# A deformable convolution's next pass prepared one row tile sooner

**Profiler page.** How to read it: one execution, slowest core, us unless ns; L and a number is a source line. 1 busy time by engine, 2 the same in 40 slices (tenths; PEclk the granted TensorE clock), 3 DMA queues, 4 the chain that set the end, 5 groups by cost and what they waited for, 6 DMA issues and landing times.

```text
span 541.5 us, 8813 instructions
## 1 busy us (share of the span) xinstructions
PE 454.5 (84%) x3036; PEld 193.0 (36%) x3046; DVE 345.9 (64%) x480; ACT 235.5 (43%) x455; POOL 48.8 (9%) x82
## 2 busy tenths in 40 slices
PE   0816869999999999998897869987999879987991
PEld 0410112222222222221222336555646454655771
DVE  6636958788778878880427674647566385647743
ACT  1400036677677767777432541074215612381211
POOL 4094400000000000120010130000010001000000
PEclk9985559999999999999999959999899889997997
DMA  7399900000000000000000000000000000000101
GB/s 283 78 207 221 192 11 2 1 2 1 1 0 1 0 1 0 1 2 1 1 0 2 0 1 1 1 1 1 1 2 1 1 1 1 1 2 2 40 1 43
DMA packets 8481, 15.04 MB, mean 28 GB/s; under 512 B 2763, under 2 KB 3083, under 8 KB 8446
## 3 DMA queue, kind: packets, MB, share of 16 engines
q10 hardware_dynamic: 3772, 7.32, 5.8%
q1 hardware_dynamic: 3762, 4.81, 3.4%
q0 software_dynamic: 912, 2.43, 2.0%
HBM read 10.23 MB, written 4.26 MB: 27 GB/s over the span
## 4 chain that ended last, share of the span: by engine, by line
PE 72%; DVE 10%; ACT 9%; DMA 5%; issue 4%; ACTq 0%; SPq 0%; DVEq 0%
PE ps L1251 14%; PE ps L1075 13%; PE ps L1175 11%; PE ps L1086 11%; PE ps L1067 9%; PE ps L1160 4%; DVE mx L723 3%; ACT arena L597 3%; DMA k_parts<-arena 3%; ACT arena L601 2%; PE ps L1048 2%; DVE arena L889 2%; ACT arena L571 2%; PE ps L1141 1%; PE ps L1183 1%
## 5 line engine op out<-in xcount | busy, mean ns | idle before, releaser
L723 DVE TENSOR_REDUCE mx<-ps 128x1 f32<-128x1024 f32 x128 | 152.8, 1222 | 46.5 <-PE ps L1067 45.3
L571 ACT ACTIVATE arena<-ps 128x512 f32<-128x512 f32 x256 | 139.1, 595 | 79.8 <-PE ps L1075 77.8
L1067 PE MATMUL ps<-arena 96*128 (+1 forms) x256 | 104.8, 428 | 16.2 <-DMA arena<-k_parts 12.5
L1075 PE MATMUL ps<-arena 98*128 (+1 forms) x256 | 98.5, 392 | 14.5 <-ACT arena L571 5.9
L1251 PE MATMUL ps<-arena 128*128 128x140 f32 (+9 forms) x576 | 85.8, 307 | 12.8 <-DVE arena L908 12.8
L1251 PEld LDWEIGHTS ps<-arena 128*128 128x128 f32 x576 | 74.0, 206 | 21.0 <-DVE arena L908 14.1
L587 ACT COPY arena<-ps 128x512 f32<-128x512 f32 x32 | 19.1, 596 | 137.7 <-PE ps L1175 137.7
L1175 PE MATMUL ps<-wdc_sb,flat 128*32 128x256 f32 x1024 | 67.5, 405 | 1.5 <-ACT arena L601 1.5
L1086 PE MATMUL ps<-arena 128*32 128x512 f32 x512 | 67.4, 604 | 0.0
L1075 PEld LDWEIGHTS ps<-arena 98*128 (+1 forms) x256 | 24.1, 97 | 118.0 <-ACT arena L571 59.8
L825 DVE COPY arena<-ps 128x512 f32<-128x512 f32 x32 | 22.1, 690 | 45.0 <-PE ps L1175 44.8
(11 more groups left out here) (121 smaller groups left out, 295.2 us busy)
## 6 DMA issues: line engine op xcount, KB each, us to landing
arena<-k_parts ACTq DMA_DIRECT2D x24, 128.0 KB, 6.5
arena<-q_parts SPq DMA_DIRECT2D x12, 128.0 KB, 4.3
k_parts<-arena ACTq DMA_DIRECT2D x6, 256.0 KB, 6.5
arena<-q_parts POOLq DMA_DIRECT2D x12, 128.0 KB, 6.4
wdc_sb<-in_w_dc ACTq DMA_DIRECT2D x1, 1024.0 KB
q_parts<-arena SPq DMA_DIRECT2D x3, 256.0 KB, 2.2
q_parts<-arena POOLq DMA_DIRECT2D x3, 256.0 KB, 5.9
coef_sb<-in_coef ACTq DMA_DIRECT2D x1, 578.2 KB, 8.5
```

What stands on the lines that cost most here:

```text
L571: nc.scalar.activation(probs[:, u % PBUF, :], ps[:, u % 2, :], ACT.Exp, scale=float(HD) ** -0.5).then_inc(probs_ready, 1)
L723: nc.vector.reduce_max(mx[:, i:i + 1], ps[:, buf:buf + 2, :], AX.XY).then_inc(max_taken, 1)
L1067: last = nc.tensor.matmul(ps[:, 2 + 2 * (i % 2) + keys, :], q_stack[0:STACK, head_cols(g, j, qt * 128, 128)], k_stack[0:STACK, head_cols(g ...
L1075: nc.tensor.matmul(ps[:, u % 2, :], k_stack[0:STACK + 2, head_cols(g, j, kt * 128, 128)], q_stack[0:STACK + 2, head_cols(g, j, half * HALF ...
```

**Starting point.**

| | before |
|---|---|
| device time, median of 3 | 549.14 us (548.56 to 549.16) |
| the profiled execution | 543.35 us, span 541.5 us |
| TensorE busy (matmul) | 454.5 us, 84% |
| VectorE busy | 345.9 us, 64% |
| ScalarE busy | 235.5 us, 43% |
| mean granted TensorE clock | 0.920 |
| chain that ended last, by engine | PE 72%, DVE 10%, ACT 9%, DMA 5% |

**Computes.**

```python
dy1, dx1 = build_offset(conv2d(x, w_tm1, b_tm1), conv2d(x, w_tr1, b_tr1))
out = deform_conv(x, dy1, dx1, w_dc1)
out = jax.nn.relu(group_norm(out, g1, be1, GROUPS))
...
py = hh - pad + dil * ki + dy
px = ww - pad + dil * kj + dx
sampled = bilinear_sample(x, py, px)
return jnp.einsum('nckhw,ock->nohw', sampled, w.reshape(w.shape[0], C, 9))
```

**Patch.** In the lists of `chunk`, the broadcasts `py` and `px` of the next pass come one row tile sooner (from tiles 4 to 7 to tiles 3 to 6), with the absolute values that ScalarE takes from them. The clips on VectorE also come one row tile sooner. The two `far` products go from tile 4 to tile 6, behind the last broadcast. The broadcasts wait for the offsets themselves, which the `far` products did ahead of them.

```diff
     if t + 1 < PASSES:
         n = t + 1
         items += {2: [("conv", n, 0), ("conv", n, 1)],
-                  4: [("far", n, 0), ("far", n, 1), ("py", n, 0)],
-                  5: [("px", n, 0), ("py", n, 1)],
-                  6: [("px", n, 1), ("py", n, 2), ("y", n, 0, 0), ("y", n, 0, 1)],
-                  7: [("px", n, 2), ("yc", n, 0), ("y", n, 1, 0), ("y", n, 1, 1)]}.get(r, [])
+                  3: [("py", n, 0)],
+                  4: [("px", n, 0), ("py", n, 1)],
+                  5: [("px", n, 1), ("py", n, 2)],
+                  6: [("px", n, 2), ("far", n, 0), ("far", n, 1), ("y", n, 0, 0), ("y", n, 0, 1)],
+                  7: [("yc", n, 0), ("y", n, 1, 0), ("y", n, 1, 1)]}.get(r, [])
...
-            CUTS = {5: (("py", 0),), 6: (("px", 0), ("py", 1)), 7: (("px", 1), ("py", 2), ("px", 2))}
+            CUTS = {4: (("py", 0),), 5: (("px", 0), ("py", 1)), 6: (("px", 1), ("py", 2)), 7: (("px", 2),)}
...
                     else:
+                        pe.wait_ge(offs_ready, 2 * t + 2)
                         mm = points(bank, item[2], kind == "px")
```

**Predicted.** TensorE was taken to pace the kernel where the change acts, standing still twice at each change of pass. A gain of 3.5 to 4.7 us, three times, gave 10 to 14, taken as 11: 538 us, between 531 and 546.

**Effect.** Change in run time: -2.9%.

The changed kernel takes 532.96 us (median of 4, 529.82 to 534.44) against 548.85 us (median of 4) for the kernel before: ratio 0.971, 95% interval 0.966 to 0.976, so 15.9 us less.

A forecast was written before the change was run, and what follows sets the result against it.

The forecast's parts named there:

- this wait: At the new pass's first row tile, TensorE's 2.84 us wait for the first sampling product shrinks by about 2 us, to 0.7.
- ScalarE's backlog: About 5 us a tile, not removed but moved to tiles 4 and 5, where two column products cover part of it.
- 1.4 us of stall left there: Ahead of the last broadcast, which also waits for a VectorE copy now behind ScalarE's accumulator copy: 1.4 us of stall.
- a fall of the clock behind it, 1.4 us: After the earlier stall the clock may fall again, costing 1.4 us and eating what the first accumulation gains.
- what the first accumulation gains: In the new pass's first accumulation, 0.9 to 2.1 us lie to gain, as the clock behind the shrunken stall should hold.
- 4.7 us a change: Of 6.8 us lying ahead of the new pass at each change, some 2 stay and 4.7 go.
- 3.5 to 4.7: Net gain in us at each change of pass, three times: 10 to 14 us, taken as 11.
- two waits for ScalarE, 1.35 and 1.17 us: In row tile 6's chunk, TensorE waits 1.35 and 1.17 us for banks ScalarE is still emptying with absolute values.
- a fall of the clock behind them, 1.4 us: In row tile 6, the 32 products behind the waits take 3.36 us in place of 1.93: 1.4 us.

**Why the prediction was right in direction and range, and where a term was mis-sized.**

The forecast was 538 us, from 531 to 546; the kernel took 533.0 against 548.9 before. The gain of 15.9 us is nearly one and a half times the 11 that were forecast.

**The main cause.** At each of the three changes of pass, VectorE clipped three tents (factors of the new pass's weights; 2.69 us) between its last copy and the new pass's first sampling product, and TensorE waited 2.84 to 3.38 us for that product. The change moves two of these clips one row tile sooner, to where VectorE waits for TensorE anyway. With only these two clips moved and nothing else, the kernel took 536.8 us against 547.8 before, and the three changes of pass took 110.6 us in place of 121.0: 10.4 of the 16.4 us, of which 6.0 are idle time of TensorE and 4.4 busy time at a higher clock. The forecast named this wait and put it at 0.7 us after; it measured 0.83, 0.83 and 1.37 us.

**The rest.** The other 6.0 us come with the broadcasts and absolute values one row tile sooner, and the first three clips with them. The broadcasts gained 3.9 us in these stretches with all clips left where they were (544.0 us in all). As forecast, ScalarE's backlog is moved and not removed, and two column products now stand ahead of a broadcast and cover part of it. The forecast had 1.4 us of stall left there, behind a VectorE copy; it measured 1.16, 1.48 and 1.15 us. The trace names that copy for the 1.48 us and nothing for the other two, yet the copy is not the cause: with the copy ahead of the accumulator's sums, the stretches took 104.3 us in place of 104.6, and waits of 1.35, 0.98 and 1.35 us stood in tile 6 instead, for ScalarE. What holds TensorE there is how long ScalarE needs for the absolute values.

**Why the two halves gain more together.** All clips sooner with the broadcasts as before gained only 4.6 us in time (542.4), though the end of the pass was as short as with the last two alone (38.7 and 39.1 us). VectorE works in its order: of the clips moved to tiles 4 and 5, two came before their absolute values were done, VectorE stood there 2.81 and 3.08 us, the copy behind the first was late, TensorE waited 2.84 us for its bank, and tiles 3 to 7 took 77.8 us in place of 71.6. With the broadcasts one tile sooner too, tiles 3 to 7 took 68.5 us. The forecast did not see this; its reckoning did not need it, as the change moves both. No run moved the broadcasts and the last two clips only, so whether the first three clips gain anything by being sooner is not shown. The Trainium skill ("PSUM — Partial Sum Buffer", Engine vs sequencer instructions) calls VectorE's queue a strict FIFO; the copy held up behind the 2.81 us wait agrees.

**The term that was mis-sized.** This is the clock. The forecast took the stall that stays ahead of the last broadcast to cost a fall of the clock behind it, 1.4 us, which would eat what the first accumulation gains. It did not: behind that wait of 1.48 us the accumulation took 2.41 us at a granted clock of 1.00, and the same behind the 1.16 and 1.15 us. In the three stretches TensorE's busy time for the same work fell by some 7.9 us (6.4 by the records, 1.5 for the missing ones), 2.6 a change, of which the forecast had counted 0.2 to 1.4. Most of it is the first accumulation of the new pass: 4.36, 3.21 and 4.42 us before, 2.38, 2.53 and 2.38 after, 4.7 us in all. The forecast's own terms held this: 4.7 us a change, with 0.9 to 2.1 for the accumulation and nothing or 1.4 off, make 4.2 to 6.8, yet it wrote 3.5 to 4.7; the measured 5.5 lies within them. It had also left out the 32 products behind the first accumulation: at the first and third changes they took 3.21 and 2.67 us before and 1.93 us after, but at the second 2.71 us before and 3.41 us after, 1.3 us in all and not sure each time. The Trainium skill ("TensorE: Matmul & The Clock Gate", HAM oscillation — how this bites in real kernels) describes this pattern for a kernel that waits for DMA: the waits of TensorE bring its clock down, and the work behind pays for it. Here the waits were for VectorE, and the accumulations behind them ran at granted clocks of 0.50 to 0.71 before.

**The waits came out near in part by luck.** The forecast read two waits for ScalarE, 1.35 and 1.17 us, and a fall of the clock behind them, 1.4 us, at the second change of pass, and counted them at all three. At the other two the second wait was 0.17 us and the products behind it took 1.07 and 1.07 us, with no loss. The waits it named summed to 14.6 us before and 6.8 after, so 7.7 went where it had 9.8 (three times 3.3). Waits of 0.2 to 0.4 us for banks, which it had not counted, gave another 0.9 or so. The total of 11 us was thus made of a wait counted too often, a fall of the clock in tile 6 counted three times that was there once, and a clock behind the new pass's wait that was left out.

**The move of the products for the limits** had no term in the forecast, and rightly: with them back in tile 4 the three stretches took 104.2 us against 104.6.

What stays open is how the 6.0 us that come with the broadcasts divide between waits and clock: with the missing records put back, some 2.5 us are waits and 3.5 clock, an estimate from one profiled execution each.

**What to carry to other kernels.**

Before a boundary that the work can't cross (a new pass, a new layer), look at what the engine that feeds the first product still has to do in its own order, and move what is not needed there into its idle time of the stretch before. Move it no further than to where its inputs are ready: a wait in an in-order engine holds up the copies behind it, and so the banks of the engine that sets the pace. When a wait names a releaser, test it by taking that one away, since the wait may only move to the next one; and count a wait of TensorE with the clock behind it, here some 7.9 us beside 8.5.

**What the runs showed of the hardware that was not expected.**

The length of a wait did not decide alone whether the clock fell. In the one execution of the changed kernel, a wait of 0.83 us was followed, behind the first accumulation, by 32 products in 1.93 us at one change of pass (granted clock 1.00) and in 3.41 us at another (0.54); behind a wait of 1.37 us the first accumulation took 2.38 us there, and 3.40 us in the kernel with the products for the limits back in tile 4.

The part ahead of the passes, in which these kernels do the same work, ended between 318.4 and 325.8 us in seven profiled executions. That is 7.4 us, more than most of the single moves gained, so the stretches of the passes were needed to tell them apart.
